# One-hot columns of an edge group by four compares with a value per partition instead of one compare of two spread tensors

## What was changed

The one compare per group, 128x192 elements with both operands spread (the column numbers over the tiles, the local destinations over the 48 columns), becomes one compare per tile, 128x48 elements, of the column numbers with one value per partition. The values written to `hot`, its buffers and the semaphore steps stay as they are.

```diff
                     c = groups_of(k)[n]
                     at_least(dve, scattered, k * NG + (n + 1 - HB))
-                    dve.tensor_tensor(hot[:, n % HB, 0:c, :], over(iota[:, 0:SPAN], c),
-                                      wide(dst_loc[:, q, n * GT:n * GT + c], SPAN), ALU.is_equal).then_inc(hot_ready, 1)
+                    for t in range(c):
+                        last = dve.tensor_scalar(hot[:, n % HB, t, :], iota[:, 0:SPAN],
+                                                 dst_loc[:, q, n * GT + t:n * GT + t + 1], None, ALU.is_equal)
+                    last.then_inc(hot_ready, 1)
```

## What the kernel has to compute

```python
h = jnp.maximum(_layernorm(x, axis=-1), 0.0)
# layer 0
msg = jax.nn.relu(jnp.concatenate([h[src], edge_attr_128], axis=-1) @ W_msg + b_msg)
summed = jax.ops.segment_sum(msg, dst, num_segments=n)
counts = jax.ops.segment_sum(jnp.ones((msg.shape[0],), x.dtype), dst, num_segments=n)
mean_msg = summed / jnp.maximum(counts, 1.0)[:, None]
u = jnp.concatenate([h, mean_msg], axis=-1) @ W_upd + b_upd
x = x + jax.nn.relu(_layernorm_affine(u, gamma, beta) + h)
# layer 1
h = jnp.maximum(_layernorm(x, axis=-1), 0.0)
h = jax.nn.relu(_gcn_conv(h, src, dst, W1, b1, n))
x = x + _gcn_conv(h, src, dst, W2, b2, n)
```

## The kernel as it stood

| | us |
|---|---|
| median of 3 runs | 2277.82 (2275.16 to 2278.10) |
| profiled execution, its own time | 2275.58 |
| span of its trace | 2273.8 |
| GpSimd busy | 1536.1 (68% of the span) |
| VectorE busy | 1505.2 (66%) |
| TensorE busy | 1894.9 (83%) |
| ScalarE busy | 1041.9 (46%) |
| all 391 compares that write `hot`, together | 133.2 |

### Profiler output for the unedited kernel

How to read it: one execution, slowest core, us unless ns; L and a number is a source line. 1 busy time by engine, 2 the same in 40 slices (tenths; PEclk the granted TensorE clock), 3 DMA queues, 4 the chain that set the end, 5 groups by cost and what they waited for, 6 DMA issues and landing times. The chain is left out here.

```text
span 2273.8 us, 61342 instructions
## 1 busy us (share of the span) xinstructions
PE 1894.9 (83%) x16345; PEld 1436.4 (63%) x16345; DVE 1505.2 (66%) x7448; ACT 1041.9 (46%) x2435; POOL 1536.1 (68%) x1587
## 2 busy tenths in 40 slices
PE   4599888888888888888988888889888898875787
PEld 3277666666666666666666666666666666664776
DVE  5587666766766767677677676667767677665424
ACT  4065554545554455454554544545554455443001
POOL 1777777777777777777777777777777777770001
PEclk9799999999999999999999999999999999996887
DMA  6344444444444444444444444444444444453763
GB/s 189 102 146 136 130 117 133 127 127 130 115 134 120 134 129 116 134 121 132 129 116 135 120 132 124 122 134 120 123 129 127 129 124 125 124 157 123 285 250 136
DMA packets 240728, 309.20 MB, mean 136 GB/s; under 512 B 157187, under 2 KB 173824, under 8 KB 240313
## 3 DMA queue, kind: packets, MB, share of 16 engines
q1 hardware_dynamic: 188098, 200.22, 28.8%
q0 software_dynamic: 51008, 105.73, 17.6%
q10 hardware_dynamic: 1332, 0.48, 0.1%
HBM read 258.92 MB, written 47.35 MB: 135 GB/s over the span
## 5 line engine op out<-in xcount | busy, mean ns | idle before, releaser
L411 POOL DMA_INDIRECT work<-y_table,src_rows x1563 | 1519.1, 972 | 524.8 <-issue 462.7
L580 DVE TENSOR_SCALAR cell_hot<-cell_key,cell_of 128x392 bf16<-128x392 f16 x2352 | 651.7, 330 | 49.5 <-issue 41.1
L925 PE MATMUL bank<-work,wu_cat 128*128 128x512 f32 (+1 forms) x782 | 469.4, 684 | 239.9 <-DMA work<-y_table,src_rows 239.2
L807 ACT ACTIVATE cells<-cell_banks 128x784 fp8e4<-128x784 f32 x392 | 322.7, 823 | 610.4 <-PE cell_banks L934 610.4
L917 PEld LDWEIGHTS bank<-wm_bot,work 128*128 128x128 f32 x3126 | 449.2, 208 | 207.6 <-issue 207.6
L934 PE MATMUL cell_banks<-cell_hot,low_hot 128*128 128x392 bf16 x2352 | 484.0, 341 | 42.6 <-DVE low_hot L583 41.8
L583 DVE TENSOR_SCALAR low_hot<-iota_b,keys 128x128 bf16<-128x128 bf16 x2352 | 488.0, 277 | 0.0
L917 PE MATMUL bank<-wm_bot,work 128*128 128x128 f32 x3126 | 447.8, 291 | 0.0
L947 PEld LDWEIGHTS bank<-hot,msgs 128*128 128x128 f32 x3126 | 404.2, 194 | 33.9 <-DVE aggT L594 6.6
L793 ACT ACTIVATE msgs<-bank 128x512 f32<-128x512 f32 x391 | 233.3, 597 | 417.1 <-PE bank L925 416.6
L947 PE MATMUL bank<-hot,msgs 128*128 128x48 f32 x3126 | 391.7, 269 | 0.2 <-DVE aggT L594 0.2
(11 more groups left out here) (177 smaller groups left out, 1264.5 us busy)
## 6 DMA issues: line engine op xcount, KB each, us to landing
work<-in_edges_T SPq DMA_DIRECT2D x196, 512.0 KB, 4.7
adjacency<-cells SPq DMA_DIRECT2D x48, 784.0 KB
work<-y_table,src_rows POOLq DMA_INDIRECT x1563
keys<-fields SPq DMA_DIRECT2D x784, 4.5 KB
y_table<-work SPq DMA_DIRECT2D x7, 448.0 KB, 6.2
spare<-adjacency SPq DMA_DIRECT2D x1, 3136.0 KB, 11.5
work<-adjacency SPq DMA_DIRECT2D x1, 3072.0 KB, 11.9
out_nodes<-cells POOLq DMA_DIRECT2D x12, 256.0 KB, 2.6
```

The lines of the kernel that those rows point to most:

```text
L411: pool.indirect_dma_start(gathered[n][:, t, :], None, y_table[:, :], bass.IndirectOffsetOnAxis(ap=src_rows[:, q, n * GT + t:n * GT + t + 1 ...
L580: dve.tensor_scalar(cell_hot[:, w % HB, t, :], cell_key[:, :], cell_of[:, q, w, t:t + 1], None, ALU.is_equal)
L807: act.activation(cells[:, q, :, 2 * p:2 * p + 2, :].rearrange("p a w d -> p w a d"), pair.rearrange("p w (a d) -> p w a d", d=SUB), ACT.Co ...
L925: pe.matmul(pm[n % 2][:, 0:c * D], ident, gathered[n][:, 0:c, :].rearrange("p t f -> p (t f)"), start=False, stop=True).then_inc(joined, 1)
```

## A guess before measuring

The prediction took GpSimd's issue of gathers to bound the kernel, with VectorE's added compares fitting in its slack: 2277.8 + 0.5, about 2278 us. It predicted 2278.3 us, range 2273 to 2285.

## On the chip

Change in run time: +1.2%.

The changed kernel takes 2304.57 us (median; 2297.53 to 2307.74) against 2277.85 us: ratio 1.0115, 95% interval 1.0100 to 1.0131. It is 27 us slower.

A forecast was written before the change was run, and what follows sets the result against it.

The forecast's parts named there:

- GpSimd's gathers set the pace: In the iterations, GpSimd's issue of 1563 gathers, 1.279 us a step, bounds the time; VectorE has room, 69% busy.
- VectorE's cost: Over 391 groups, four small compares replacing one add 60 to 125 us of VectorE, which stays below 76% busy mid-iterations.
- Nothing of this lies on GpSimd's path: The added compares do not delay the gathers; only some tenths of a microsecond remain behind the last gather, summed as 0.5.
- the rival: VectorE's compares hold up GpSimd's gathers: 1172 more instructions would add 9 us, giving 2287 us; chance of slower 0.12.
- the gathers of exactly 0.94 us beside compares: Sign against the rival: gathers of exactly 0.94 us lie beside such VectorE compares, so these should not hold up GpSimd.

## Looking back

### Why the prediction was wrong

The prediction was 2278.3 us, in a range of 2273 to 2285; measured were 2304.6 us.

**What held.** GpSimd's gathers set the pace: every change of the span beyond a few microseconds, in all the kernels, is a change of the mean gather (972 ns before, 994 ns with the change, 949 ns in the fastest one). VectorE's cost was forecast as 60 to 125 us more busy time and under 76% busy in the middle of the iterations; measured were 128 us, 3 us above the range, and 74.6%. It has slack, and its work alone bounds nothing: the changed kernel with gaps in the sources of `cell_hot` and `low_hot`, which made those compares slower, has VectorE busy 1840 us, 335 us more than before, and is 34 us faster than the kernel before.

**The step that failed** is "Nothing of this lies on GpSimd's path", which left 0.5 us for the whole cost of the change. It looked only for waits that the program sets. The two engines also meet without any, and that cost 27 us: a gather ran 1.54 us instead of 0.94 because three `cell_hot` compares ran where it would have ended, and it ended 0.17 us behind them. The Trainium skill has this in SBUF — State Buffer, section Who interferes with whom: VectorE and GpSimd share a port pair, a one-source VectorE instruction in a two-port mode takes it as an exclusive lock, and one with two SBUF inputs contends with GpSimd's reads. The traces agree with both: with gaps put into the sources of `cell_hot` and `low_hot` none of their gathers is held at its end any more (1.0 us of excess or less in over 700), and at their start gathers are held under instructions with two tensor sources in SBUF, but not under those with one of the two in PSUM (71 gathers, -0.1 us).

**Why the rival was seen and dismissed.** The prediction named it, gave it 9 us and a small chance. Two things were wrong. It divided 55 us, by which the steps from gather to gather exceed 0.944 + 0.30 us (44 us of them are in the gathers themselves), by all 7448 VectorE instructions, as if each cost the same. It is no price per instruction: of the 44 us, 19.0 belong to gathers that started under an instruction with two tensor sources and 18.8 to others that ended under `low_hot`, while 155 more ended under `cell_hot` and lost nothing. And the gathers of exactly 0.94 us beside compares were taken as evidence against any holding; they only show that those were not held at the moment that counts.

**The main cause** of the 27 us: more gathers are held by `cell_hot` and `low_hot`, compares that the change did not touch. 82 gathers take 0.3 us or more too long, where 15 did before; their excess is 40.0 us instead of 6.2, and each of the 82 ends either 0.16 us behind the third `cell_hot` compare of a window or 0.36 us behind its third `low_hot` compare. Two experiments show that the compares named do the holding and that the new compares alone do not. With gaps put into the sources of `cell_hot` and `low_hot`, so that they no longer hold GpSimd, the changed kernel took 2238.2 us and the kernel before 2251.8: behind the first 40 no gather of the changed kernel is 0.3 us too long any more, and the loss turns into a gain of 13.6 us. With the compares of `hot` moved behind the second window's compares, and nothing else, the two took 2253.7 and 2256.4 us. Why more gathers are held is shown only in part. The four compares take about 616 ns from start to start where the one took 268, so the six `cell_hot` and `low_hot` compares of a window lie elsewhere against the gathers, which come every 1.25 us. That it depends on which compares are exchanged is shown: with one group of eight put back to the old compare, the one just ahead of a place where gathers were held 0.6 us, the loss fell from 1.15% to 0.57%. That the length of the group is what moves them is an inference, and length alone does not decide, as the last paragraph of this section shows.

**A gain that the prediction did not have.** The old 128x192 compare of two tensors held gathers that started under it: in the kernel before with the gaps, where `cell_hot` and `low_hot` no longer hold any, by 166 ns in the mean where it was the last VectorE instruction to have started 120 ns behind the gather's start. The change removes that: with the gaps, such late gathers fell from 85 to 10, and 15.6 us of excess to 1.1. In the changed kernel without gaps it is buried under the other effect.

**What stays open.** Which boundary between two VectorE compares lets GpSimd in. Four compares a group, the outer two with two tensors, lost nothing (2273.0 us); the same with the inner two lost 34 us (2306.6 us), though they take 546 and 545 ns from start to start. The place against the gather does not settle it either: in the changed kernel 31 gathers start 26 to 39 ns behind the first `cell_hot` compare of a window, and of these 9 have no excess, 18 have about 150 ns and 4 have about 640 ns. And a test with four compares of two tensors each lost as much as the change (2304.2 us), but by a chain of both holdings: all 44 gathers that are 0.3 us or more too long there and end behind `cell_hot` had started under one of these compares. Which order gives which time could not be forecast, only measured.

### What to carry to other kernels

Where GpSimd's indirect gathers set the pace, count the VectorE instructions that hold gathers as work on the critical path, by what they hold and when, not by their number: look at the spread of the gather's length (median 944, mean 972 ns here), since the excess is both the risk and the prize. Reading the sources of the large compares as an odd number of rows with gaps made VectorE slower (408 instead of 330 ns a `cell_hot` compare) and the kernels 0.9% (without the change) and 1.5% (with it) faster than the kernel before. A compare of two tensors is no neutral stand-in in a test: it holds gathers too, at their start. When such a change moves the time by about 1%, try the same instructions in another place before blaming them.

### What the runs showed of the hardware

- A gather is held at two moments. One-source compares of SBUF data hold its end. All 82 long gathers of the changed kernel end at one of two distances behind the last compare of a run: 0.156 to 0.166 us behind the third `cell_hot` or 0.352 to 0.367 us behind the third `low_hot`. Instructions with two tensor sources in SBUF hold its start (141 gathers under the 128x192 compare of `hot`, 15.9 us in the kernel before with the gaps); those with one source in PSUM do not (71 gathers, -0.1 us).
- A compare whose source is rows with gaps, in an odd number, holds no gather's end and is not held itself: in both kernels with the gaps, `cell_hot` steps by 324 ns in the median and never by over 336, where the plain `cell_hot` steps by 231 ns but up to 487. The Trainium skill, VectorE: DVE Perf Modes, section What auto-detection actually checks, gives the condition for a two-port mode, outermost counts both even or equal, which 7 rows against 392 elements miss; the steps agree with it.
- VectorE is held too: the plain `cell_hot` compares step by 248 ns in the mean of the changed kernel against a median of 231.
- Moving the one compare of a group behind the second window's six compares, with no instruction added, made the kernel before 0.64% faster (2256.4 us).
